# A two-batch gated block on one core: the first batch's column sums moved from TensorE to GpSimd

## The diff under test

In the first batch GpSimd adds the eight granules (two slices each) of every chunk into `acc`, and TensorE multiplies only `acc` with ones, 2 matmuls a chunk. `acc` is one buffer, so the additions of a chunk wait until TensorE has read the sums of the chunk before. The places of `column_sums` move: chunk 0 behind group (0, 7), chunk 1 behind (1, 7), chunk 2 behind (2, 4), chunk 3 behind (3, 1). Where chunk 0's stood, 24 short matmuls on ones (`keep_warm`) are put. VectorE's rank-one pass `pre`, which took chunks 0 to 2 in one instruction a tile, now takes chunks 0 and 1 together, chunk 2 and chunk 3 each alone, and its order of work is written out anew.

```diff
--- before.py
+++ after.py
@@ -180,6 +180,7 @@
         a2_first = sem("a2_first")
         a2_ready = sem("a2_ready")
         acc_ready = sem("acc_ready")
+        acc_pool = sem("acc_pool")
         acc_zeroed = sem("acc_zeroed")
         corr_raw = sem("corr_raw")
         corr_ready = sem("corr_ready")
@@ -262,7 +263,7 @@
 
         def summed_up(C):
 
-            return (corr_raw, C + 1) if C < NC else (acc_ready, NG * (C + 1 - NC))
+            return (acc_pool, (NG - 1) * (C + 1)) if C < NC else (acc_ready, NG * (C + 1 - NC))
 
         def a1_turns(L, q=0):
 
@@ -275,7 +276,7 @@
             return (T - PLAIN) * (8 * NC) + 16 * (q // 2)
 
 
-        PRE_SPANS = [{2: (0, 3), 3: (3, 4)}, {1: (0, 2), 2: (2, 3), 3: (3, 4)}]
+        PRE_SPANS = [{1: (0, 2), 2: (2, 3), 3: (3, 4)}] * B
         PRES = [MT * len(spans) for spans in PRE_SPANS]
 
         OPERANDS = ("A11", "A12", "S2", "S1", "S3", "S4", "A22")
@@ -591,6 +592,23 @@
             for L in range(MT):
                 rstd1(L)
                 pool_center(*beside_tile.get(L, ()))
+
+            def pool_sums(C):
+
+                def granule(j):
+                    return A2[:, C % 2, j * GK:(j + 1) * GK, :]
+
+                if C:
+                    pool.wait_ge(corr_raw, C)
+                for j in range(1, NG):
+                    for n in ((0, 1) if j == 1 else (j,)):
+                        pool.wait_ge(*a2(C * NG + n + 1))
+                    if j > 1:
+                        pool.wait_ge(acc_pool, C * (NG - 1) + j - 1)
+                    gt(acc[:, :, :], granule(0) if j == 1 else acc[:, :, :], granule(j), ALU.add).then_inc(acc_pool, 1)
+
+            for C in range(NC):
+                pool_sums(C)
 
             def add(i, name, j):
 
@@ -908,13 +926,10 @@
                 if C >= NC:
 
                     pe.wait_ge(pre_ready, PRES[0])
-                if C >= NC:
-                    pe.wait_ge(*summed_up(C))
-                else:
-                    pe.wait_ge(*a2(NG * (C + 1)))
-                parts = GK if C >= NC else KT
+                pe.wait_ge(*summed_up(C))
+                parts = GK
                 for t in range(parts):
-                    src = acc[:, t, :] if C >= NC else A2[:, C % 2, t, :]
+                    src = acc[:, t, :]
                     last = nc.tensor.matmul(corr[:, C % NC, :], ones[:, :], src,
                                             start=(t == 0), stop=(t == parts - 1))
                 last.then_inc(corr_raw, 1)
@@ -963,7 +978,7 @@
             keep_warm(16)
             product1(0, 0, 0, KH, KT)
             turn(1)
-            column_sums(0)
+            keep_warm(24)
             product1(0, 0, 1)
             product1(0, 1, 0, 0, KH)
             turn(2)
@@ -972,9 +987,12 @@
                 product1(0, c, m)
             for m in range(2):
                 product1(0, 1, m, KH, KT)
-            column_sums(1)
             for c, m in first_groups[6:]:
                 product1(0, c, m)
+                if (c, m) == (0, MT - 1):
+                    column_sums(0)
+                if (c, m) == (1, MT - 1):
+                    column_sums(1)
 
             def product_s(i, k, j):
 
@@ -1013,7 +1031,7 @@
                         product1(b, c, m)
                         if m == 0 and b * NC + c > NC:
                             column_sums(b * NC + c)
-                        if b == 0 and m == 3 - c:
+                        if b == 0 and (c, m) in ((2, 4), (3, 1)):
                             column_sums(c)
 
                 if b == 0:
@@ -1184,7 +1202,9 @@
                 first, end = PRE_SPANS[b][c]
                 dve.wait_ge(corr_ready, b * NC + end)
                 dve.wait_ge(beta_ready, b * MT + m + 1)
-                if first < c:
+                if b == 0 and c < NC - 1:
+                    dve.wait_ge(y_taken, max(g1(b, i, m) for i in range(first, end)) + 1)
+                elif first < c:
 
                     dve.wait_ge(y_taken, g1(b, c - 1, m) + 1)
                 xs = X[:, m, first * W:end * W]
@@ -1195,7 +1215,7 @@
             def take1(b, c, m):
 
                 y = g1(b, c, m)
-                if c in PRE_SPANS[b]:
+                if c in PRE_SPANS[b] and (b or c == NC - 1):
                     dve.wait_ge(pre_ready, b * PRES[0] + MT * sorted(PRE_SPANS[b]).index(c) + m + 1)
                 dve.wait_ge(y_ready, y + 1)
                 xs = X[:, m, c * W:(c + 1) * W]
@@ -1306,10 +1326,27 @@
             first_takes(6)
             betas(7)
             first_takes(7)
-            for i in range(8, 2 * MT):
-                first_takes(i)
-                if first_groups[i] == (0, MT - 1):
-                    centered(*range(2 * NG, 3 * NG))
+            first_takes(8, 9, 10, 11, 12)
+            centered(*range(2 * NG, 3 * NG))
+            first_takes(13, 14)
+            scale_corr(0)
+
+            def pres(c, *tiles):
+                for m in tiles:
+                    pre(0, c, m)
+
+            first_takes(15)
+            scale_corr(1)
+            pres(1, 0, 1)
+            take1(0, 2, 0)
+            pres(1, 2, 3)
+            take1(0, 2, 1)
+            pres(1, 4, 5)
+            take1(0, 2, 2)
+            pres(1, 6, 7)
+            take1(0, 2, 3)
+            take1(0, 2, 4)
+
             def pack_t(i, step):
 
                 w = T_PACKED[i]
@@ -1433,17 +1470,17 @@
                     dve.wait_ge(s_added, after_add(i, "X21", j))
                     take(i, j, 6, 1, 0)
 
-            for c in range(3):
-                scale_corr(c)
-
-            def pack_beside(m):
-                if m == 6:
-                    pack_t(0, 0)
-                    pack_t(0, 1)
-                if m == 7:
-                    pack_t(0, 2)
-
-            groups(0, 2, range(MT), pack_beside)
+            scale_corr(2)
+            pres(2, 0, 1, 2, 3, 4)
+            take1(0, 2, 5)
+            pres(2, 5)
+            pack_t(0, 0)
+            take1(0, 2, 6)
+            pres(2, 6)
+            pack_t(0, 1)
+            take1(0, 2, 7)
+            pres(2, 7)
+            pack_t(0, 2)
             scale_corr(NC - 1)
 
             def first_pair_early(m):
```

## The computation

```python
def fake_quant(x, scale, zp):
    q = jnp.clip(jnp.round(x / scale + zp), 0.0, 255.0)
    return (q - zp) * scale
# x: (2, 1024, 2048) f32, ctx_4096: (2, 2048, 2048) f32, L0_ffn_kernel: (2048, 2048) bool
q1, q2 = fake_quant(layernorm(x), s1, z1), fake_quant(ctx_4096, s2, z2)
x = x + tanh(g_xattn) * matmul(q1, q2)
h = layernorm(x)
x_ei = concatenate([h[..., :1638], -4.0 * h[..., 1638:]], axis=-1)
return x + tanh(g_ffn) * scale * einsum('bsi,if->bsf', x_ei, L0_ffn_kernel)
```

## Baseline

| | before |
|---|---|
| time, median of 3 runs | 671.97 us (671.95 to 671.98) |
| profiled execution, its own time | 671.98 us |
| span of the profiled execution | 670.3 us |
| TensorE matmul busy | 649.9 us (97%), 3096 instructions |
| VectorE busy | 471.0 us (70%) |
| ScalarE busy | 284.3 us (42%) |
| GpSimd busy | 140.2 us (21%) |
| chain that ended last, TensorE's share | 93%; line 918 (column sums) 2% |
| mean granted TensorE clock | 0.997 |

### One profiled run, no edit

One profiled execution on the slowest core, in us unless ns is written; L12 is line 12 of the kernel. 1 busy time (PEld: TensorE's weight loads), 2 busy tenths in 40 slices (PEclk: granted clock), 3 DMA queues, 4 the chain that ended last, 5 costly groups with the idle time before them and its releaser, 6 DMA issues.

```text
span 670.3 us, 8441 instructions
## 1 busy us (share of the span) xinstructions
PE 649.9 (97%) x3096; PEld 300.3 (45%) x3120; DVE 471.0 (70%) x718; ACT 284.3 (42%) x293; POOL 140.2 (21%) x230
## 2 busy tenths in 40 slices
PE   3979999999999999999999999999999999999997
PEld 3534444444444444444444444444444444444443
DVE  4996349898988796667724569959888898655131
ACT  4765482084932225555755173646661311111000
POOL 1372000022124440111001000002141634123121
PEclk9989999999999999999999999999999999999999
DMA  8999980015357979898994373002456676636103
GB/s 304 401 337 262 307 296 7 0 20 111 58 103 142 312 213 255 185 250 145 302 250 128 105 240 134 0 1 32 94 95 126 157 167 115 191 64 164 56 1 125
DMA packets 156633, 104.90 MB, mean 157 GB/s; under 512 B 133808, under 2 KB 133808, under 8 KB 152624
## 3 DMA queue, kind: packets, MB, share of 16 engines
q1 hardware_dynamic: 156448, 104.35, 59.7%
q10 hardware_dynamic: 144, 0.00, 0.0%
HBM read 54.53 MB, written 16.78 MB: 106 GB/s over the span
## 4 chain that ended last, share of the span: by engine, by line
PE 93%; DMA 2%; SPq 2%; DVE 1%; issue 1%; POOL 0%; ACT 0%; DVEq 0%; POOLq 0%
PE Y L901 32%; PE Y L1006 23%; PE corr L1006 21%; PE Y L937 16%; DMA KW<-in_ctx 2%; PE corr L918 2%; SPq L370 1%; DVE bn L1079 1%; SPq L360 1%; ACT cq L681 0%; DVE A1T L1260 0%; POOL A L587 0%; DVE X L1396 0%; POOL w L559 0%; DVE mv L1083 0%
## 5 line engine op out<-in xcount | busy, mean ns | idle before, releaser
L901 PE MATMUL Y<-A,A1T 128*128 128x512 bf16 x1002 | 223.0, 381 | 5.7 <-issue 3.2
L901 PEld LDWEIGHTS Y<-A,A1T 128*128 128x128 bf16 x1024 | 99.9, 98 | 126.8 <-issue 5.7
L937 PE MATMUL Y<-KW,XT 128*128 128x512 fp8e4 x512 | 110.8, 379 | 0.0
L600 POOL TENSOR_TENSOR X<-X,A 128x512 f32<-128x512 f32 x48 | 71.4, 1507 | 133.1 <-DVE A L1402 72.3
L1079 DVE BATCH_NORM_STATS2 bn<-X 128x6 f32<-128x512 f32 x128 | 78.9, 678 | 2.9 <-issue 2.7
L937 PEld LDWEIGHTS Y<-KW,XT 128*128 128x128 f16 x512 | 50.1, 98 | 60.4
L1202 DVE SCALAR_TENSOR_TENSOR X<-Y,par,X 128x512 f32<-128x512 f32 x64 | 47.0, 744 | 25.0 <-PE Y L901 25.0
L681 ACT ACTIVATE cq<-stage,par 128x1024 uint8<-128x1024 f32 x44 | 52.3, 1228 | 14.2 <-DVE A L1144 7.6
L1006 PE MATMUL Y<-KW,XT 128*128 128x512 fp8e4 x256 | 56.1, 379 | 0.0
L573 POOL TENSOR_TENSOR w<-mv,par 128x1 f32<-128x1 f32 x16 | 5.0, 310 | 239.6 <-DVE mv L1083 239.6
L686 ACT ACTIVATE A<-cq,par 128x1024 bf16<-128x1024 uint8 x40 | 43.9, 1141 | 19.4 <-PE Y L901 18.8
(11 more groups left out here) (126 smaller groups left out, 766.2 us busy)
## 6 DMA issues: line engine op xcount, KB each, us to landing
stage<-in_ctx SPq DMA_DIRECT2D x48, 512.0 KB, 5.9
X<-in_x SPq DMA_DIRECT2D x16, 1024.0 KB, 7.3
out<-X SPq DMA_DIRECT2D x15, 1024.0 KB, 4.7
KW<-in_ctx SPq DMA_DIRECT2D x16, 512.0 KB, 9.4
KW<-in_L_ffn_kernel SPq DMA_DIRECT2D x2, 2048.0 KB, 11.0
A1T<-a SPq DMA_TRANSPOSE x32, 4.5
out<-X SPq DMA_DIRECT2D x1, 512.0 KB, 2.6
out<-X SPq DMA_DIRECT2D x2, 256.0 KB, 2.4
```

Source lines behind the costliest of these rows:

```text
L600: gt(xs, xs, u_temp[:, j], ALU.add).then_inc(s_added, 1)
L901: last = nc.tensor.matmul(Y[y % 4][:, :], A1T[:, t, m, :], A2[:, C % 2, t, :], start=(t == 0), stop=(t == KT - 1))
L937: last = nc.tensor.matmul(Y[q % 4][:, :], XT[:, m % 2, t // UK, h, t % UK, :], KW[:, t, q * W:(q + 1) * W], start=(t == 0 and h == 0), sto ...
```

## Timing with the edit

The kernel now needs 1.4% more time.

| | before | after |
|---|---|---|
| time, median (4 runs each) | 671.98 us (671.95 to 672.77) | 681.33 us (680.29 to 682.54) |
| ratio after / before | | 1.0137, 95% interval 1.0125 to 1.0149 |
| span of the profiled execution | 670.3 us | 679.2 us |
| TensorE matmul busy | 649.9 us | 643.9 us |
| GpSimd busy | 140.2 us | 205.5 us |

The kernel became 9.35 us slower, while TensorE, which bounds it, had 6 us less to do. Three parts of the page of the kernel after: busy time by engine, the span in 40 slices, and the group of GpSimd's additions.

The account below looks back on a forecast made before the run. TensorE, busy 97% of the span, was taken to bound the kernel. 672.0 - 8.7 (fewer matmuls) + 7 (wait for chunk 1's sums) + 1.3 (half clock) + 0.9 (chunks 2 and 3) = 672.5 us, range 667.5 to 676.0.

Parts of the forecast that it names:

- Fewer matmuls, a gain of 8.7 us: TensorE's column sums: 64 matmuls become 8; the first 16 fill a hole, the other 48 less 8 give 40 x 0.217 us.
- a hole: The first 16 column-sum matmuls end at 29.4, just when VectorE has copied the turned tile, so removing them gains nothing.
- 2.4 us for an addition, the second chunk's sums ready at 94.9 to 96, TensorE waiting 6.5 to 7.6 us: GpSimd's seven additions take 16.8 us a chunk; chunk 1's start at 78.1, while TensorE wants the sums at 88.4.
- 1.3 us for the half clock behind that wait: After TensorE's idle stretch at chunk 1's sums the clock comes back at half, costing 1.3 us more.
- Chunks 2 and 3 have five groups each, 17.35 us, against 16.8 us or more: a wait of 0 to 2 us in all: At chunks 2 and 3, TensorE's five groups nearly cover GpSimd's additions, leaving 0 to 2 us of waiting for both together.
- 0.9 us in the sum: Last term added to the forecast time, for the wait of 0 to 2 us at chunks 2 and 3.
- Everything behind follows TensorE, with VectorE having less slack: After the chunks' sums, the rest of the kernel keeps TensorE's pace; VectorE has less slack; no size given.
- the rival that it names: GpSimd's disturbed additions take 2.8 us each and the kernel 676 us; given some weight, slower overall at chance 0.35.

## Review

### Why the prediction was wrong

The main cause of the slowdown is that GpSimd adds chunk 1's eight granules in the stretch where TensorE has only three groups to do. TensorE waits for them, and beside them VectorE centres chunk 2 (adds the negated zero point to its quantized values) at less than a third of its speed. With that chunk's sums alone put back on TensorE the kernel took 674.2 us and not 681.3: 7.2 of the 9.35 us lost. The wait was forecast, and its loss stood in the sum. What the forecast lacked is mostly at chunk 3, whose additions VectorE's packing slows (three passes over 128x4096 16-bit words, for the second product), and behind it.

- **Fewer matmuls, a gain of 8.7 us: right.** The trace after shows 8.5 us. The 16 matmuls of chunk 0 indeed stood in a hole: in both kernels the next product began 0.15 us after the turned tile had been copied.
- **2.4 us for an addition, the second chunk's sums ready at 94.9 to 96, TensorE waiting 6.5 to 7.6 us: right in the time, partly by luck.** They were ready at 95.1 and the wait was 7.05 us. But undisturbed an addition of 128x1024 took 2.12 us, 2.24 with its gap (13.46 / 6); with the centring moved to ScalarE the wait was 5.50 us. Only the slowed pace beside VectorE's centring (15.01 / 6 = 2.50 us) brought the forecast about. The Trainium skill's page "GPSIMD Engine Reference", section 3.1, has 4497 ns for an addition of 2048 fp32 elements and explains about 2.6 cycles an element by one read port for both operands. By that half the size would be an estimated 2.25 us; the trace comes near it, with 16-bit operands, at 2.12 us.
- **1.3 us for the half clock behind that wait: right in kind.** The clock stood at 0.50, the lower of its two levels (1.2 of 2.4 GHz), for 2.96 us after 7 us of idleness, and the five groups behind took 1.5 us too long. The Trainium skill's page "TensorE: Matmul & The Clock Gate", section "What's actually happening", calls the share of clock pulses that are let through K/N and says that it is set by how busy the PE has been recently; the trace agrees, with 0.50 in this window.
- **"Chunks 2 and 3 have five groups each, 17.35 us, against 16.8 us or more: a wait of 0 to 2 us in all", 0.9 us in the sum: the step that failed.** The margin of 0.5 us was taken as nearly enough. Chunk 2 held (15.8 us). In chunk 3, VectorE's packing stretched single additions up to 3.99 us, and seven took 20.3 us: a wait of 3.12 us. With the packings cut to 8 of 512 columns, six additions fell from 17.98 to 13.46 us and the wait was gone.
- **"Everything behind follows TensorE, with VectorE having less slack": named, but given no price, and it failed too.** From chunk 3's sums VectorE needs 23.0 us (136.4 to 159.4) until the first operand of the second product has arrived, about as long as before. But before the change TensorE had seven groups to do in that time (24.2 us); the sums now stand one group later, and six groups are 20.7 us. That cost 2.6 us. The changed kernel's trace shows them as 1.8 us of half clock and a wait of 0.80 us, but the clock is not the cause: with ScalarE centring chunk 2 there was no half clock at this place, with the packings cut there was no wait for the sums either, and each time the second product still started 23.8 us after the sums, with a wait of 1.5 us for the operand. Another 2.8 us came between 256 us and the end, with waits for transposed operands (0.95 and 1.53 us). They are absent in the profile of the kernel with chunk 1's sums on TensorE; no run isolates them.
- **What was not forecast at all: that the additions slow VectorE.** The centring of chunk 2 took 2.6 us an instruction and not 0.74. With chunk 1's additions left running but unread, the kernel still took 679.9 us, against 674.2 without them. With the centring moved to ScalarE and the additions awaited, it took 680.6. So the forecast of that stretch was right through one of two causes that end at the same time (95.1 and 96.3 us), and taking away TensorE's wait alone, as with the unread additions, gained 1.4 us. A second accumulator, with which chunk 1's additions could start earlier, is not among the runs.

The terms that were mis-sized or missing, 3.12 + 2.63 - 0.9 = 4.85 us in the first batch and 2.8 us behind it, turn the forecast of 672.5 into about 680.2, against 681.3 measured. The upper end of the range, 676.0, was given as the time with additions of 2.8 us. By the forecast's own terms these make 19.6 us a chunk, hence waits of 9.3 us at chunk 1 and 2.25 us at each of chunks 2 and 3, and 678.4 us; the range was too narrow even for the rival that it names.

### What to carry to other kernels

Work moved to an idle engine has to be timed as a chain: when may it start (here, when its only buffer has been read), how long does it take, and how much work has the bounding engine until it asks. Then list what runs on VectorE beside GpSimd in that stretch, in both directions: here each centring instruction took 1.9 us longer, nearly a whole addition of 2.12 us. Last, ask what the bounding engine meets next: the half clock behind a wait cost 1.5 us where TensorE went on without another wait, and nothing where VectorE's list had it waiting anyway.

### What the runs showed of the hardware

GpSimd and VectorE took turns, as far as the trace shows: beside chunk 1's additions one centring instruction ran to each addition, both every 2.52 us (additions from 80.07, 82.59 and 85.12, centring from 80.39, 82.92 and 85.45). A centring instruction (128x1024, uint8 to bf16, one input in SBUF) took 0.74 us alone and 2.60 us beside them, an addition 2.12 and 2.38 us. `scalar_tensor_tensor` with one input in SBUF and one in PSUM took 0.75 us in both cases. The two-input packing of 128x4096 16-bit words took 2.29 us alone and 2.68 us beside the additions, and then it was the addition that grew, from 2.12 to as much as 3.99 us. The rows are the additions of chunk 3, with the packings cut to 8 of 512 columns; the figures are minimum, median and maximum in ns, then first and last start in us.

```profile
L608 POOL TENSOR_TENSOR acc<-acc,A x6: 2117/2124/2128, 118.4 to 129.8; 128x1024 f16<-128x1024 f16 x6
```

And in the changed kernel:

```profile
L608 POOL TENSOR_TENSOR acc<-acc,A x6: 2113/2528/3993, 117.7 to 133.6; 128x1024 f16<-128x1024 f16 x6
```

The Trainium skill's page "SBUF — State Buffer", section "Who interferes with whom", says that a VectorE instruction in a 2-port mode and a GpSimd one block each other for a whole instruction, that one with two SBUF inputs contends with a GpSimd instruction that reads SBUF, and that one with at most one SBUF input outside those modes does not contend. The trace agrees for the packing and for `scalar_tensor_tensor`; the centring behaves like the first kind, but no row shows its mode.

TensorE's clock did not fall behind every wait. It fell to half behind waits of 7.05 and 5.50 us, and behind the wait of 3.12 us in the changed kernel (0.50 from 137 to 140 us) and that of 3.13 us with chunk 1's sums on TensorE; behind a wait of 3.11 us, with ScalarE centring chunk 2, it stayed at full. Behind the single waits of 0.80 to 1.53 us in the changed kernel no matmul was slower; behind waits of 1.57 and 1.92 us within 7 us, with the additions unread, it was at 0.54 for 3 us.

What stays open is why one wait of 3.1 us had half clock behind it and the other had not, and why waits for transposed operands turned up at 312 and 394 us in the changed kernel and in the ones with small packings alone (0.5 and 2.0 us) or with ScalarE's centring (a wait of 1.1 us there, and 1.6 us for VectorE at 394), hardly with the additions unread (0.2 us in all), and not in the ones with chunk 1's sums on TensorE and no additions in their place.
